# Order of the last attention steps and their PSUM banks, before the output projection

**Profiler page.** How to read it: one execution, slowest core, us unless ns; L and a number is a source line. 1 busy time by engine, 2 the same in 40 slices (tenths; PEclk the granted TensorE clock), 3 DMA queues, 4 the chain that set the end, 5 groups by cost and what they waited for, 6 DMA issues and landing times.

```text
span 2803.8 us, 41521 instructions; the slowest of 8 cores (2794.0 to 2803.8 us)
## 1 busy us (share of the span) xinstructions
PE 2696.4 (96%) x13798; PEld 1299.7 (46%) x14068; DVE 1562.2 (56%) x2690; ACT 1008.7 (36%) x1667; POOL 244.3 (9%) x361
## 2 busy tenths in 40 slices
PE   5999999999998999899999999999999999999996
PEld 3555555555554444444444444444444444444442
DVE  5444444444455567866666666666666842275444
ACT  3455555555555112333333323333333610062112
POOL 0100000000000000011111111110111100002122
PEclk9999999999999999999999999999999999999998
DMA  9542132131142445222222222222222666658987
GB/s 242 120 69 39 29 58 42 25 64 34 27 82 64 157 177 182 92 61 63 63 62 56 62 63 63 61 55 58 63 63 51 186 206 185 195 152 276 268 249 235
DMA packets 108638, 301.25 MB, mean 107 GB/s; under 512 B 44816, under 2 KB 45200, under 8 KB 102288
## 3 DMA queue, kind: packets, MB, share of 16 engines
q0 software_dynamic: 38352, 140.63, 21.0%
q1 hardware_dynamic: 70080, 157.94, 18.7%
HBM read 241.48 MB, written 90.70 MB: 118 GB/s over the span
## 4 chain that ended last, share of the span: by engine, by line
PE 90%; DMA 4%; DVE 2%; issue 2%; ACT 1%; POOL 0%; SPq 0%; DVEq 0%; ACTq 0%; POOLq 0%
PE ps L1666 37%; PE ps L1732 17%; PE ps L1563 15%; PE ps L1572 7%; PE ps L1645 6%; PE ps L1614 2%; PE ps L1625 2%; DMA ZZ<-zs 2%; DMA CF<-x 1%; PE ps L1601 1%; PE ps L1602 1%; PE ps L1657 1%; DMA YL<-ys 1%; PE ps L1546 0%; DVE STT L913 0%
## 5 line engine op out<-in xcount | busy, mean ns | idle before, releaser
L1666 PE MATMUL ps<-AT,WS 128*128 128x512 bf16 x2758 | 633.6, 379 | 7.3 <-DVE FX L992 1.8
L1732 PE MATMUL ps<-SL,ZZ 128*128 128x512 bf16 x2415 | 535.7, 381 | 17.3 <-DMA ZZ<-zs 11.2
L1666 PE MATMUL ps<-HD,WS 128*128 128x512 bf16 x2071 | 482.0, 379 | 5.2 <-DVE XO L904 3.0
L1563 PE MATMUL ps<-AT,WQK 128*128 128x512 bf16 x1980 | 452.5, 379 | 3.6
L1666 PEld LDWEIGHTS ps<-AT,WS 128*128 128x128 bf16 x2816 | 275.6, 98 | 338.3 <-issue 8.0
L1732 PEld LDWEIGHTS ps<-SL,ZZ 128*128 128x128 bf16 x2464 | 241.1, 98 | 311.7 <-issue 26.9
L1666 PEld LDWEIGHTS ps<-HD,WS 128*128 128x128 bf16 x2112 | 206.6, 98 | 252.6 <-issue 3.8
L1563 PEld LDWEIGHTS ps<-AT,WQK 128*128 128x128 bf16 x2048 | 197.6, 98 | 220.0 <-issue 1.4
L851 DVE TENSOR_REDUCE STT<-ps 128x1 f32<-128x640 f32 (+4 forms) x256 | 177.6, 735 | 194.2 <-PE ps L1602 134.3
L871 DVE COPY PT<-ps 128x1024 bf16<-128x1024 bf16 (+2 forms) x176 | 96.2, 577 | 247.6 <-PE ps L1614 247.5
L1572 PE MATMUL ps<-WV,AT 128*128 128x512 bf16 x996 | 226.8, 380 | 4.5 <-DMA WV<-wl 2.9
(11 more groups left out here) (152 smaller groups left out, 2731.6 us busy)
## 6 DMA issues: line engine op xcount, KB each, us to landing
ZZ<-zs SPq DMA_DIRECT2D x90, 704.0 KB, 6.0
zs<-ZS POOLq DMA_DIRECT2D x44, 640.0 KB, 5.6
WR<-wgu SPq DMA_DIRECT2D x44, 512.0 KB, 3.5
CF<-x SPq DMA_DIRECT2D x16, 1024.0 KB, 12.6
WQK<-wl POOLq DMA_DIRECT2D x32, 512.0 KB, 5.8
XO<-x SPq DMA_DIRECT2D x16, 1024.0 KB, 6.0
x1s<-XO POOLq DMA_DIRECT2D x16, 1024.0 KB, 4.2
zs<-ZB POOLq DMA_DIRECT2D x88, 128.0 KB, 2.4
```

What stands on the lines that cost most here:

```text
L1563: ins = e.matmul(o, w[:, k * P:(k + 1) * P], h1T(k, q * 512, 512), start=(k == 0), stop=(k == NKE - 1))
L1666: ins = e.matmul(bank(u, b), wset(n, w, k), moving(p, m, k), start=(k == 0 and m not in "547"), stop=(k == 7), skip_group_check=True)
L1732: return e.matmul(dbank(n, m), ZZ[ZSLOT[n, m]][:, k * P:(k + 1) * P], SL[k][:, s:s + 512], start=start, stop=stop, skip_group_check=True)
```

**Timings so far.**

| What | Value |
|---|---|
| median of 3 executions | 2806.05 us (2805.97 to 2811.42) |
| the profiled execution's own time | 2805.28 us |
| span of its slowest core (core 2) | 2803.8 us |
| spans of all 8 cores | 2794.0 to 2803.8 us |
| PE (TensorE matmul) busy | 2696.4 us, 96% of the span |
| DVE (VectorE) busy | 1562.2 us, 56% |
| ACT (ScalarE) busy | 1008.7 us, 36% |
| the chain that ended last | PE 90%, DMA 4%, DVE 2%, issue 2%, ACT 1% |
| L1645, output projection, on the slowest core | first matmul at 904.3 us, last start at 1148.7 us |

**Task.**

```python
# per core: x is 2048 x 2048; 16 heads of 128; window 512; 4 chunks of 512 queries
x = x + layernorm(attention(layernorm(x)))       # attention ends in  attn @ w_out.T
x = x + layernorm(ffn(layernorm(x)))             # quantised gate, up and down weights

# attention of one head and one chunk of 512 queries against this chunk and the one before
scores = q @ k.T / sqrt(128) + band_mask
probs  = softmax(scores)
out    = probs @ v                               # "P.V"
# then, over all heads:
attn = concat(heads)                             # 2048 x 2048
y    = attn @ w_out.T                            # the output projection
```

**Change tried.** The end of `HEADS` is put in another order: normalisation of pair 63, `out0`, two transpose groups of pair 63, P.V 62, the third transpose group, P.V 63. `out0` takes the other bank of the two, that of P.V 61, and waits for unit 254 where it waited for 255. The last unit, P.V 63, takes the bank of P.V 62 and waits for that unit's eviction (u - 1) where it waited for u - 2. The amount of computation is the same.

```diff
--- before.py
+++ after.py
@@ -109,7 +109,7 @@
             out.append(("tp", ci - 1, 2))
     assert not todo
     ci = NCI - 1
-    return out + [("pv", ci - 1), ("nm", ci), ("out0",)] + [("tp", ci, g) for g in range(NGRP[ci % 4])] + [("pv", ci)]
+    return out + [("nm", ci), ("out0",), ("tp", ci, 0), ("tp", ci, 1), ("pv", ci - 1), ("tp", ci, 2), ("pv", ci)]
 
 
 LEAD = lead_steps()
@@ -460,9 +460,15 @@
         def obank(r):
 
 
-            b = (len(UN) + 1) % 2
+            b = len(UN) % 2
             src, i = [(ps1, b), (ps1, 1 - b), (ps0, 2), (ps0, 3), (ps0, 0), (ps0, 1)][r % 6]
             return src[:, i * 512:(i + 1) * 512]
+
+        def unit_bank(u):
+
+
+            i = (u - (u == len(UN))) % 2
+            return ps1[:, i * 512:(i + 1) * 512]
 
         def qk_slot(x):
             return 2 * (x[1] % 2) + "qk".index(x[0])
@@ -1311,7 +1317,7 @@
         def act_unit(e, s):
 
             u = UN[s]
-            src = ps1[:, (u % 2) * 512:(u % 2) * 512 + 512]
+            src = unit_bank(u)
             e.wait_ge(un_mm, u)
             if s[0] == "qk":
                 h, kind, q = s[1:]
@@ -1549,8 +1555,10 @@
 
         def pe_unit(e, s):
             u = UN[s]
-            o = ps1[:, (u % 2) * 512:(u % 2) * 512 + 512]
-            if u >= 3:
+            o = unit_bank(u)
+            if u == len(UN):
+                e.wait_ge(un_ev, u - 1)
+            elif u >= 3:
                 e.wait_ge(un_ev, u - 2)
             if s[0] == "qk":
                 h, kind, q = s[1:]
@@ -1633,7 +1641,7 @@
             if n == 0:
                 e.wait_ge(at_ld[st % 3], 16 * (st // 3 + 1))
             if r == 0:
-                e.wait_ge(un_ev, len(UN) - 1)
+                e.wait_ge(un_ev, len(UN) - 2)
             elif r == 1:
                 e.wait_ge(un_ev, len(UN))
                 e.wait_ge(ex_done, 16 * NH)
```

**After the run.** About level: a run takes 0.22% less time than it did.

The changed kernel takes 2801.56 us, against 2806.05 us before (medians). The ratio is 0.9978 with a 95% interval of 0.9969 to 0.9988, which is 6.2 us (3.4 to 8.7) of 2806. A second set of runs beside the kernel before gave 0.9986 (0.9975 to 0.9996), 3.9 us. The two intervals overlap from 3.4 to 7.0 us. The medians are over all runs and stand 4.5 us apart; the ratio leaves out the runs in which all cores of a die were slower at a lower granted clock.

What follows compares the result with a forecast made beforehand. The prediction took TensorE to bound the kernel behind the change. Removed waits of 2.8 us plus a clock drop gone on about half of the cores made about 3.5 us of 2806, so 2802.6 us, range 2798.8 to 2806.6.

Steps and rivals of the forecast that it cites:

- TensorE bounds what follows, so the gain is kept: Behind the change: matmuls busy 228.39 of 231 us, so nearly all time saved is kept to the kernel's end.
- The first block covers copy, normalisation and eviction: End of heads: the projection's first block, about 3.5 us, follows the transposes at once, covering copy and normalisation; no P.V 62 needed.
- The sum of three idle times: Waits ahead of P.V 62 (1.29 us), the first block (0.98) and the third transpose group (0.50) go: 2.8 us.
- The wait ahead of the last P.V stays though it now shares a bank: The wait ahead of P.V 63 stays, now for the eviction of P.V 62 as well.
- The clock: First block: half-rate matmuls cost core 2 1.5 us; with two waits gone the drop goes on about half the cores.
- The way to a slower kernel: Half-rate stretch stays, comes three more times behind the block, 1.5 us each: 2807.8 us; over 0.2% slower had chance 0.03.

Runs made afterwards that it cites:

- the second profile: The changed kernel run once more, unaltered, beside the kernel before: ratio 0.9986 (0.9975 to 0.9996), 3.9 us.

**Why the prediction was right, with one term too small.**

**Main cause.** (P.V is the product of probabilities and V of one pair of head and chunk, and the pairs are numbered 0 to 63.) The first block of the output projection now fills the time in which TensorE waited for copies, normalisation and an eviction at the end of the heads. On cores that run at full clock both before and after, the stretch from the last transposes of head-chunk pair 62 to the projection's second block went from 12.30 to 9.44 us, 2.86 us. In addition, before, six of eight cores ran part of that stretch at half clock (2.4 GHz is full, 1.2 half) and took 1.6 to 3.5 us more; after, none ran the first block so. The mean over the cores fell from 13.90 to 9.55 us: 4.35 us, of which about 2.9 are waits and 1.5 the clock. The measured time fell by 6.2 us (3.4 to 8.7) in one set of runs and by 3.9 us (1.1 to 7.0) in another. The median was 2801.56 us where 2802.6 was forecast, within the stated range of 2798.8 to 2806.6. A gain of over 0.2% had been given a chance of 0.17; the first set shows 0.22%, the second 0.14%, so on which side of that line the gain lies is not settled.

**TensorE bounds what follows, so the gain is kept.** The forecast kept the whole gain to the end, because TensorE is busy nearly all the time behind the change. It held up to the feed-forward stage, which starts 3.9 us earlier in the mean of the cores; from the projection's second block to it every core takes about 234.9 us before and after. Behind that, the last stage lasts 539 to 553 us depending on the core with no change to it, so the traces do not show the 4 us at the end; only the measured times do.

**The first block covers copy, normalisation and eviction.** It held for the copy and the eviction, and for all but the end of the normalisation. The sum of three idle times of 1.29, 0.98 and 0.50 us gave 2.8 us against 2.86 measured, but part of that agreement is luck. A row's idle time begins at the modelled end of the matmul before, up to 0.16 us after the next could have started, so a removed wait is worth more than it shows. With the new banks alone and the old order, the wait of 0.98 us went and the stretch lost 1.14. By the starts of the matmuls the three waits are worth 1.33, 1.14 and 0.66 us, 3.1 in sum. Against that, the transposes behind the block start about 0.2 us late, for the normalisation, and the wait ahead of the last P.V grew from 0.78 to 0.86 us; the prediction had both at nothing. Where the clock fell in P.V 61, ahead of the stretch, the normalisation came later still and the transposes waited 0.7 to 1.0 us for it: on one core of eight in one profile of the changed kernel, on four in the other.

**The wait ahead of the last P.V stays though it now shares a bank.** It held, at 0.86 us where it was 0.78. The profile names the copy of its transposes as what ends the wait, as before. But on core 2 the copy ends at 911.73 us and the eviction of the P.V before it at 911.71. With that P.V put ahead of all transposes, so that its eviction is done long before, the wait is 0.78 us again. So the extra 0.08 us fit the shared bank; which of the two ends the wait is not shown.

**The clock.** The mechanism was right and the term too small. The prediction took the 1.5 us that core 2 lost in the first block and expected the drop to go on about half of the cores, about 0.7 us in all. In the first block it went on all six that had it, and the stretch won 1.5 us by it in the mean. On two of them it had cost more than the one block: one lost the clock already in P.V 62, the other in P.V 61 and again behind it. Outside the stretch the change did not stop the drops: in P.V 61, one core of eight had one before, and one and four in the two profiles after. Counted from the transposes ahead of P.V 61, the second profile won 3.96 us, of which about 1.1 are the clock. That the idle time was the cause in the first block is shown by a pair of runs. When the first block of the changed kernel was made to wait for the last exponential, with TensorE idle, five of eight cores took 13.5 to 14.1 us for the stretch and three took 11.2. With eight throw-away matmuls in the same wait all eight took 11.2. The reverse experiment agrees: ten throw-away matmuls in the waits of the old kernel gave all eight cores a first block at full clock and brought its stretch from 13.90 to 12.57 us in the mean. Its total time did not measurably change (ratio 1.0000, 0.9988 to 1.0011).

The Trainium skill, "TensorE: Matmul & The Clock Gate", section "A second HAM failure mode: psum-queue depth-cycling", says that short idle times between groups of matmuls, if frequent, make the clock go back and forth between its two levels. The trace agrees: no single wait ahead of the slowed block on core 2 was over 1.29 us in the 5 us before it, and the clock there fell to 0.60 of full in the mean of the next 3 us.

**The way to a slower kernel.** More half-clock stretches among the short steps behind the block did not come in the short steps: one core of sixteen had one right behind them, in the second block, where eight matmuls took 3.51 us instead of 1.89, at a cost of 1.7 us. Three other kernels had the same on one core of eight each: the two in which the changed kernel's first block waits for the last exponential, with and without throw-away matmuls, and the old kernel with its waits filled.

**What stays open.** Whether the 6.2 us of the first set hold 2 us beyond this stretch. The repeat says 3.9 us, and 4.35 lies inside both intervals, so nothing more is needed, but neither set excludes it. Open too is why the clock falls on some cores and not on others: the runs show that it falls behind idle time and that filling it helps, not what decides it on one core.

**What to carry to other kernels.**

Where a stage drains in short dependent steps, put an independent block of the next stage into the drain; here that needed only a PSUM bank that was already free, in place of the one about to be used. Count not only the waits that it fills but also the clock that TensorE loses by them: read the length of the first matmuls behind the waits on every core, since here two cores of eight showed nothing, and read the blocks ahead of and behind the place you changed as well, since a drop can move out of the stretch that you compare. For a gain of 0.15% compare the stretch core by core in the traces, since the slowest core was chosen by a stage that the change does not touch.

**What the runs showed of the hardware.**

TensorE's granted clock fell to half (1.2 for 2.4 GHz) behind short waits (0.84, 1.29 and 0.98 us on core 2), in a tail where it was busy about half of the time (5.2 of 10 us on core 2, 894 to 904 us), on some cores and not on others that ran the same program. One fall cost 1.6 to 1.7 us (stretches of 13.90 to 13.99 us on four cores, against 12.30), more than the longest wait of that stretch. The weight loads on core 2 before show the rate directly; they stand 0.43 us apart, where the matmuls of the block at full clock stand 0.215 apart (905.20 to 906.92 us, 1.72 us for eight).

```profile
904.91 0.15 PEld L1645 LDWEIGHTS ps<-CF,AH 128*128 128x128 bf16 x1 [0.27 <-issue]
905.34 0.15 PEld L1645 LDWEIGHTS ps<-CF,AH 128*128 128x128 bf16 x1 [0.28 <-issue]
905.77 0.15 PEld L1645 LDWEIGHTS ps<-CF,AH 128*128 128x128 bf16 x1 [0.28 <-issue]
```

The same page of the Trainium skill, section "Wait — 56ns, not 53.3ns?", gives 426.7 ns between matmuls of 512 columns at the lower clock and 215.7 ns at the higher, which this trace bears out.

Matmuls whose result nobody reads kept the clock up when they stood in a wait: with eight of them five slow first blocks of eight became none, though one core was slow in the second block (3.48 us for 1.89). They cost nothing there (11.23 us on the cores at full clock with and without them). The ten in the old kernel's waits cost up to 0.1 us (12.34 to 12.40 us against 12.30 on five cores).
